# One attention's scores and P·V products issued as pairs of heads on halves of the PE array

**Trace summary.** One profiled execution on the slowest core, in us unless ns is written; L12 is line 12 of the kernel. 1 busy time (PEld: TensorE's weight loads), 2 busy tenths in 40 slices (PEclk: granted clock), 3 DMA queues, 4 the chain that ended last, 5 costly groups with the idle time before them and its releaser, 6 DMA issues. The chain is left out here.

```text
span 3005.3 us, 59527 instructions
## 1 busy us (share of the span) xinstructions
PE 2551.4 (85%) x18758; PEld 2045.9 (68%) x18758; DVE 1806.3 (60%) x5571; ACT 1271.9 (42%) x3319; POOL 603.3 (20%) x782
## 2 busy tenths in 40 slices
PE   6089999999999978979999999999620699999970
PEld 5068888788888867966777777777410588888860
DVE  4067777777777755535666666666561365555534
ACT  3034444444444424535777777777300233333310
POOL 0011111111111116003333333333107100000017
PEclk9589999999999988988999999999755799999985
DMA  5300000000000004420000000000102222222213
GB/s 161 138 25 17 14 17 13 19 13 15 17 14 17 13 5 127 140 71 15 25 19 19 19 19 19 19 20 18 43 0 75 82 70 70 70 74 82 66 36 109
DMA packets 109226, 135.52 MB, mean 45 GB/s; under 512 B 12500, under 2 KB 96508, under 8 KB 109052
## 3 DMA queue, kind: packets, MB, share of 16 engines
q1 hardware_dynamic: 96864, 114.86, 12.6%
q0 software_dynamic: 12288, 19.72, 2.3%
HBM read 96.82 MB, written 37.68 MB: 45 GB/s over the span
## 5 line engine op out<-in xcount | busy, mean ns | idle before, releaser
L388 ACT ACTIVATE a_prob<-a_prob,a_low 100x461 f32<-100x461 f32 x256 | 174.2, 680 | 587.0 <-DVE a_low L718 587.0
L1980 DVE CUSTOM_DVE_ANT_0 a_prob<-a_scores,a_mask 100x361 f32<-100x361 f32 x512 | 251.5, 528 | 93.0 <-PE a_scores L1868 74.7
L1704 ACT ACTIVATE a_prob<-a_prob,a_low 100x361 f32<-100x361 f32 x512 | 301.1, 590 | 10.3 <-DVE a_low L1980 10.3
L1884 PEld LDWEIGHTS a_pt<-ident,a_prob 100*121 100x121 f32 x1536 | 185.2, 186 | 139.3 <-issue 95.6
L586 PEld LDWEIGHTS a_o<-a_V,a_PT 116*100 116x100 f32 x2048 | 219.6, 170 | 84.5 <-issue 84.4
L1720 ACT ACTIVATE a_PT<-a_pt 121x600 f32<-121x600 f32 x256 | 172.0, 672 | 174.9 <-PE a_pt L1884 171.3
L568 PE MATMUL a_scores<-a_KT,a_QT 128*100 128x461 f32 x512 | 240.1, 550 | 0.2 <-DVE a_low L718 0.2
L1884 PE MATMUL a_pt<-ident,a_prob 100*121 100x100 f32 x1536 | 229.2, 285 | 1.6 <-ACT a_PT L1720 1.5
L1868 PE MATMUL a_scores<-a_KT,a_QT 32*100 32x361 f32 x1024 | 221.5, 510 | 5.5 <-POOL a_KT L1596 4.8
L586 PE MATMUL a_o<-a_V,a_PT 116*100 116x64 f32 x2048 | 218.5, 251 | 0.0
L718 DVE CUSTOM_DVE_ANT_0 a_prob<-a_scores,a_mask 100x461 f32<-100x461 f32 x256 | 163.1, 637 | 89.9 <-PE a_scores L568 75.0
(11 more groups left out here) (316 smaller groups left out, 6959.5 us busy)
## 6 DMA issues: line engine op xcount, KB each, us to landing
a_ctx_in<-in_ctx SPq DMA_DIRECT2D x64, 256.0 KB, 2.7
e_rows<-disp SPq DMA_DIRECT2D x24, 500.0 KB
eout<-e_y SPq DMA_DIRECT2D x96, 125.0 KB
raw_up<-in_W SPq DMA_DIRECT2D x8, 1024.0 KB, 10.2
raw_down<-in_W SPq DMA_DIRECT2D x8, 1024.0 KB, 5.3
raw_up<-in_pre SPq DMA_DIRECT2D x8, 1024.0 KB, 10.3
raw_gate<-in_gate SPq DMA_DIRECT2D x8, 1024.0 KB, 12.4
raw_down<-in_post SPq DMA_DIRECT2D x8, 1024.0 KB, 14.8
```

Source lines behind the costliest of these rows:

```text
L388: nc.scalar.activation(prob[:, h % 4, 0:SK0], prob[:, h % 4, 0:SK0], ACT.Exp, bias=low[:, h % 4:h % 4 + 1], scale=-1.0, accum_out=rsum[:, ...
L1704: nc.scalar.activation(prob[:, k % 8, 0:SC], prob[:, k % 8, 0:SC], ACT.Exp, bias=low[:, k % 8:k % 8 + 1], scale=-1.0, accum_out=rsum[:, tu ...
L1884: last = nc.tensor.transpose(pt_ps[:KC1, r, c * S:(c + 1) * S], prob[:, k % 8, c * KC1:(c + 1) * KC1], ident[:S, :S])
L1980: v.tensor_tensor_reduce(out=prob[:, k % 8, 0:SC], in0=scores_ps[SCORE_BANK[k]][:S, 0:SC], in1=mask[:, turn_of, :], scale=1.0, scalar=FLT_ ...
```

**Starting point.**

| what | value |
|---|---|
| time, median of 3 (lowest to highest) | 3009.67 us (3003.7 to 3011.57) |
| profiled execution: its time / its span | 3007.08 us / 3005.3 us |
| stretch of the first attention's loop, 75 to 1150 us: PE busy | 962.31 of 1075 us, granted clock 0.94 |
| same stretch: VectorE, ScalarE, GpSimd busy | 719.46, 418.64, 142.57 us |
| PE's waits there that the list shows: for the normalised output (L732) | 84.2 us in 2 waits, the longest 83.1 us |
| VectorE's waits for context rows from memory, before their norm (L663) | 83.5 us |
| PE's next: for the normed row (L760) | 6.8 us in 2 waits |
| VectorE copy of the transposes of P, 116x400 (L725) | 128 times, median 572 ns |
| ScalarE copy of the transposes of P, 116x400 (L395) | 128 times, median 483 ns |
| ScalarE copy of two heads' transposes in the second attention, 121x600 (L1720) | 256 times, median 672 ns |
| VectorE mask and minimum, 100x461 (L718), in the stretch | 245 times, mean 637 ns |

**Reference program.**

```python
def _L0_xattn_ref(x, latents, mask, Wq, Wkv, Wo, ...):
    xn = layernorm(x, ln_x_g, ln_x_b)            # context, 361 x 256
    ln = layernorm(latents, ln_l_g, ln_l_b)      # latents, 100 x 256
    q = ln @ Wq
    k, v = jnp.split(jnp.concatenate([xn, ln], axis=1) @ Wkv, 2, axis=-1)
    ...                                          # 8 heads
    sim = jnp.einsum('bhid,bhjd->bhij', q * scale, k) * scale
    sim = jnp.where(full_mask[:, None, None, :], sim, max_neg)
    attn = jax.nn.softmax(sim, axis=-1)          # 100 x 461 per head
    out = jnp.einsum('bhij,bhjd->bhid', attn, v)
    return layernorm(out.reshape(b, m, INNER) @ Wo, ln_o_g, ln_o_b)
x = x + _L0_xattn_ref(ctx_1024, _layernorm(x), ...)
x = x + _L0_ffn_ref(_layernorm(x), Wr, W1, W2)   # 8 experts, top 1: the routing is done batch by batch in the attention's loop
x = x + _L1_xattn_ref(...)                       # 16 heads of 16
x = x + _L1_ffn_ref(...)
```

**Change tried.**

- Q is kept as it comes, without zeros; the scores of the two heads of a pair read 64 rows each, at partitions 0 and 64.
- P·V has V as weights (64 columns) and the transposed P moving (100 columns); the two heads of a pair write partitions 0 to 63 and 64 to 127. The output so comes out transposed. What is transposed instead is the inverse of the sums, spread over 512 columns by GpSimd, and one multiply on VectorE gives the scaled transposed output.
- Scores, transposes of P (both heads into one two-bank tile) and minima are issued for a pair in every second part step; scores run two pairs ahead of the transposes. All copies of the transposes are ScalarE's, one per pair.
- The input norms run two batches ahead, the routing's choice and positions a batch later; the bias of the output norm is added to X by GpSimd ahead of time, which takes an add of VectorE away.
- The projections alternate between the two PSUM banks for keys and values.

```diff
-        QT = sb("QT", [P, 2, M0T, 2, S])
+        QT = sb("QT", [P, 2, M0T, S])
...
-        rinv = sb("rinv", [S, H0])
-        PT = sb("PT", [KC0, 2, NC0, S])
-        On = sb("On", [S, I0])
+        rinv8 = sb("rinv8", [S, H0])
+        rinv = sb("rinv", [S, I0])
+        PT = sb("PT", [KC0, 2, 2, NC0 * S])
+        RT = sb("RT", [P, M0T * S])
...
-        pt_ps = [pb(f"pt{i}", [P, NC0, P]) for i in range(2)]
-        o_ps = pb("o", [P, I0])
+        pt_ps = pb("pt", [P, 2, 512])
+        o_ps = pb("o", [P, 512])
...
-        V_BANK = (1, 1, 1, 0)
+        PAIRS = H0 // 2
+        K_BANK = (1, 0, 1, 0)
+        V_BANK = (1, 0, 1, 0)
...
+                def add_out_b(b):
+                    wait_apart(pool, lat_read, b + 1, pool_tally)
+                    nc.gpsimd.tensor_tensor(out=row(X, b), in0=row(X, b), in1=out_b[:, :], op=ALU.add).then_inc(b_added, 1)
+                def spread_sums(b):
+                    wait(pool, rT_done, b)
+                    wait_apart(pool, sums_inverted, b + 1, pool_tally)
+                    nc.gpsimd.tensor_copy(rinv[:, :].rearrange("p (h d) -> p h d", h=H0), rinv8[:, :, None].broadcast_to([S, H0, HD0])).then_inc(rinv_ready, 1)
...
+                def exp(b, turn_of, k):
+                    act.wait_ge(masked, H0 * b + k + 1)
+                    nc.scalar.activation(prob[:, k % 4, 0:SK0], prob[:, k % 4, 0:SK0], ACT.Exp, bias=low[:, k % 4:k % 4 + 1],
+                                         scale=-1.0, accum_out=rsum[:, turn_of, k:k + 1]).then_inc(exp_done, 1)
+                def exp_of_pair(b, turn_of, s, r):
+                    if s < PAIRS:
+                        exp(b, turn_of, 2 * s + r)
+                    elif is_within(b + 1):
+                        exp(b + 1, 1 - turn_of, 2 * (s - PAIRS) + r)
+                def pT_evacuate(b, s):
+                    wait(act, pv_done, PAIRS * b + s - 1)
+                    act.wait_ge(pT_done, PAIRS * b + s + 1)
+                    nc.scalar.activation(PT[:, s % 2, :, :], pt_ps[:KC0, :, 0:NC0 * S], ACT.Copy).then_inc(PT_ready, 1)
...
                 def front_step(b, turn_of, h):
+                    if h == 1:
+                        kvT_evacuate(b)
                     if h == 2:
-                        kvT_evacuate(b)
+                        kvT_round(b)
+                    if h == 3:
+                        k_evacuate(b, turn_of, 0)
                     if h == 4:
-                        k_evacuate(b, turn_of, 0)
+                        k_evacuate(b, turn_of, 1)
                     if h == 5:
-                        k_evacuate(b, turn_of, 1)
+                        k_evacuate(b, turn_of, 2)
+                        k_evacuate(b, turn_of, 3)
...
                 def body(b, turn_of):
                     for h in range(H0):
-                        if h % 2:
-                            pT_evacuate(b, h)
-                        if h == 1:
-                            k_evacuate(b, turn_of, 3)
-                        if not is_first(b) and h <= 2:
+                        if is_within(b + 1):
+                            front_step(b + 1, 1 - turn_of, h)
+                        if is_at_least(b, 1):
                             tail_step(b - 1, h)
-                        if not is_last(b):
-                            front_step(b + 1, 1 - turn_of, h)
-                        if h + LAG < H0:
-                            exp(b, turn_of, h + LAG)
-                        elif not is_last(b):
-                            exp(b + 1, 1 - turn_of, h + LAG - H0)
-                        if not is_first(b) and h > 2:
...
                 def front_step(b, h):
+                    if h == 0:
+                        z_transposes(b)
                     if h == 2:
-                        z_transposes(b)
-                    if h == 3:
                         pe.wait_ge(kvT_ready, 4 * (b + 1))
                         queries(b)
-                    if h == 4:
                         pe.wait_ge(kvT_split, DC * (b + 1))
                         keys(b, 0)
+                    if h == 3:
+                        pe.wait_ge(QT_ready, b + 1)
+                        keys(b, 1)
+                    if h == 4:
+                        pe.wait_ge(KT_ready, M0T * b + 1)
+                        keys(b, 2)
+                        pe.wait_ge(KT_ready, M0T * b + 2)
+                        keys(b, 3)
                     if h == 5:
-                        pe.wait_ge(KT_ready, M0T * b + 1)
-                        keys(b, 1)
+                        pe.wait_ge(KT_ready, M0T * b + 3)
+                        values(b, 0)
+                        pe.wait_ge(KT_ready, M0T * b + 4)
+                        values(b, 1)
                     if h == 6:
                         pe.wait_ge(V_ready, NC0 * b + 1)
-                        values(b, 1)
+                        values(b, 2)
                     if h == 7:
-                        pe.wait_ge(KT_ready, M0T * b + 2)
-                        keys(b, 2)
                         pe.wait_ge(V_ready, NC0 * b + 2)
-                        values(b, 2)
...
-                def o_transposes(b):
-                    pe.wait_ge(O_ready, b + 1)
+                def r_transposes(b):
+                    pe.wait_ge(rinv_ready, b + 1)
                     wait(pe, dest_ready, b)
                     for m in range(M0T):
-                        last = nc.tensor.transpose(oT_ps[:, m, :], On[:, m * P:(m + 1) * P], ident[:S, :S])
-                    last.then_inc(oT_done, 1)
+                        last = nc.tensor.transpose(rT_ps[:, m * S:(m + 1) * S], rinv[:, m * P:(m + 1) * P], ident[:S, :S])
+                    last.then_inc(rT_done, 1)
...
-                def score(b, turn_of, h):
-                    n = H0 * b + h
+                def score(b, turn_of, s):
+                    if s == 0:
+                        pe.wait_ge(QT_ready, b + 1)
+                    pe.wait_ge(KT_ready, M0T * b + s + 1)
+                    for r in range(2):
+                        rows = slice(r * HD0, (r + 1) * HD0)
+                        wait(pe, masked, H0 * b + 2 * s + r - 1)
+                        mm(scores_ps[r][:S, 0:SK0], QT[rows, turn_of, s, :], KT[rows, turn_of, s, :],
+                           start=True, stop=True).then_inc(scores_done, 1)
+                def score_of_pair(b, turn_of, s):
+                    if s < PAIRS:
+                        score(b, turn_of, s)
+                    elif is_within(b + 1):
+                        score(b + 1, 1 - turn_of, s - PAIRS)
+                def transposes(b, s):
+                    wait(pe, PT_ready, PAIRS * b + s)
+                    for r in range(2):
+                        k = 2 * s + r
+                        pe.wait_ge(exp_done, H0 * b + k + 1)
+                        for j in range(NC0):
+                            last = nc.tensor.transpose(pt_ps[:KC0, r, j * S:(j + 1) * S], prob[:, k % 4, j * KC0:(j + 1) * KC0], ident[:S, :S])
+                    last.then_inc(pT_done, 1)
+                def weigh(b, turn_of, s):
+                    pe.wait_ge(PT_ready, PAIRS * b + s + 1)
+                    if s == 0:
+                        pe.wait_ge(V_ready, NC0 * (b + 1))
+                        wait(pe, OT_ready, b)
+                    for j in range(NC0):
+                        for r in range(2):
+                            h = 2 * s + r
+                            last = mm(o_ps[r * HD0:(r + 1) * HD0, s * S:(s + 1) * S], V[:, turn_of, j, h * HD0:(h + 1) * HD0],
+                                      PT[:, s % 2, r, j * S:(j + 1) * S], start=(j == 0), stop=(j == NC0 - 1))
+                    last.then_inc(pv_done, 1)
+                def tail_step(b, turn_of, h):
                     if h == 0:
-                        pe.wait_ge(QT_ready, 2 * b + 2)
-                    if h % 2 == 0:
-                        pe.wait_ge(KT_ready, M0T * b + h // 2 + 1)
-                    wait(pe, masked, n - 1)
-                    mm(scores_ps[h % 2][:S, 0:SK0], QT[:, turn_of, h // 2, h % 2, :], KT[:, turn_of, h // 2, :],
-                       start=True, stop=True).then_inc(scores_done, 1)
-                def transposes(b, h):
-                    n = H0 * b + h
-                    pe.wait_ge(exp_done, n + 1)
-                    wait(pe, PT_ready[h % 2], (H0 // 2) * b + h // 2)
-                    for j in range(NC0):
-                        last = nc.tensor.transpose(pt_ps[h % 2][:KC0, j, 0:S], prob[:, h % 4, j * KC0:(j + 1) * KC0], ident[:S, :S])
-                    last.then_inc(pT_done, 1)
-                def weigh(b, turn_of, h):
-                    pe.wait_ge(PT_ready[h % 2], (H0 // 2) * b + h // 2 + 1)
-                    if h == 0:
-                        pe.wait_ge(V_ready, NC0 * (b + 1))
-                        wait(pe, O_ready, b)
-                    for j in range(NC0):
-                        last = mm(o_ps[:S, h * HD0:(h + 1) * HD0], PT[:, h % 2, j, :], V[:, turn_of, j, h * HD0:(h + 1) * HD0],
```

(244 more changed lines are left out.)

93 lines of the change are left out of this document (33 added, 60 removed).

**Effect.** The kernel now needs 2.9% more time.

The kernel became slower: 3093.86 us (3092.6 to 3096.47, four runs) against 3008.1 us, a ratio of 1.0287 with a 95% interval of 1.0269 to 1.0305. The profiled execution after took 3096.47 us at a span of 3094.7 us.

A forecast was written before the change was run, and what follows sets the result against it. PE was taken to set the first attention's pace: 30.7 us a batch less 3.9 saved plus 1.2 of waits gives 28.0; 86 us saved over 32 batches, less 14 at the start, gives 2938 us, range 2885 to 2995.

The forecast's parts named there:

- The parts of the array work side by side, 1.0 us saved a pair, 26.8 us of PE left a batch: First attention, scores and P·V of two heads: paired matmuls overlap, saving 1.0 us a pair, 3.9 us a batch.
- 1.2 us a batch of waits, for the exponential and for the split keys: First attention: transposes wait for an exponential behind the 1.85 us context copy, keys for a split; 28.0 us a batch.
- The context copy that the forecast named: ScalarE's 1.85 us copy, claimed to delay the second pair's exponential and the keys' split; part of 1.2 us a batch.
- The wait for the third batch's context begins half a batch earlier, 14 us: Loop start: third batch's norm moves into the first body, so the 83 us wait starts earlier; about 14 us lost.
- VectorE comes down to about 19 us a batch: First attention: VectorE loses four copies, half the Q copy and an add, from 22.5 us a batch, near the new pace.
- The strongest way to a loss that was named: First attention: pairwise handoffs chain the engines, 32 us a batch, 1.3 us more, kernel about 3060 us; slower overall 0.09.

**Why the prediction was wrong.**

The forecast was 2938 us, a gain of 72 us over the kernel before: PE saves 3.9 us a batch, loses 1.2 us of it to waits, and the start costs 14 us. Measured were 3093.86 us against 3008.1 us, a loss of 86 us.

**The main cause, which the forecast did not have, is one wait of PE per batch and the granted clock that PE loses behind it.** The transposes of the inverse sums of batch b wait until the routing of batch b - 1 has computed its destinations, because both use one PSUM bank. Before, that routing was done 7.4 us before these transposes (618.3 against 625.7 us in one batch). The change puts the routing's choice and positions a batch later, into the very part steps in which these transposes stand, and keeps the wait: PE idles 2.4 us in 31 batches, 74.9 us in all. Behind this hole the granted clock of PE falls from 1.00 to 0.50 (of its two levels, 2.4 and 1.2 GHz, the lower) for about 9 us in most batches; five of the 31 distances from one batch to the next show it kept at 1.00. With the wait left in but the idle time filled with three unused matmuls the kernel took 2987.72 us and the clock stayed at 1.00: the clock alone costs 106 us. With the wait cut to 0.35 us the kernel took 2968.87 us, 1.3% less than before the change: wait and clock together turn the change from a gain into a loss; cutting the wait short gave back 125 us. The narrow matmuls are not needed for such a loss: in the kernel before, a hole of 2.0 us made by moving the transposes of the output up cost 1.4 us of clock a batch too, at 3108.06 us in all. But at about the same length a hole cost that kernel half of what it cost the kernel after (1.7 against 3.6 us of clock, the former from one run), and the cause of this difference stays open.

The Trainium skill says in "TensorE: Matmul & The Clock Gate", Part 1, that the array runs at half rate by default and that activity releases it; the rows agree, with 0.50 behind most of the holes and 0.99 to 1.00 in the stretches without one.

**"The parts of the array work side by side, 1.0 us saved a pair, 26.8 us of PE left a batch": right for these matmuls, too much for the batch.** A pair's scores take 0.95 us from start to start instead of 1.56, its P·V 0.84 instead of 1.36, 1.13 us saved a pair, 4.5 us a batch (the forecast's four times 1.0 is 4.0 and not 3.9). But a batch that kept the full clock takes, without its hole, 29.88 - 2.42 = 27.46 us instead of 30.79 us: only 3.3 us saved. The transposes of P, whose time the forecast left as it was, take 3.33 us a batch instead of 2.47 now that the eight of a pair follow each other, which gives back 0.9 us; why they take longer was not tested. The Trainium skill says in "TensorEngine Tiling (Array Packing)", Tiling Modes, that different tiles can load weights and multiply in parallel; the trace agrees: two heads' scores last 1.02 us, one head's alone lasted 0.93 us.

**"1.2 us a batch of waits, for the exponential and for the split keys": wrong place, and too small; this is the term that failed.** Neither wait shows in PE's list beyond a single 0.4 us. In its place stand 2.4 us of wait for the routing and 3.6 us of lost clock, 6.0 us a batch, and the forecast had put nothing for the clock. With the wait for the routing cut short the waits of PE are 0.35 us for the routing and 1.38 us for the normalised output, whose tile the next P·V overwrites, 1.7 us a batch. That second wait belongs to the change's new way to the scaled output: ScalarE copies the transposed inverse sums only behind the 1.85 us context copy, an exponential and two more copies of the next context, and VectorE stands idle 0.70 us for that copy before it multiplies. The context copy that the forecast named is thus in the chain, but it holds up another result. So even with the wait cut short a batch takes 29.2 us and not 28.0.

**"The wait for the third batch's context begins half a batch earlier, 14 us": right.** VectorE waits 98.8 us for these rows instead of 83.5 us, 15.3 us more. What reaches PE is less: its first transposes for the output (of the normalised output before, of the inverse sums now) come 9.8 us later than before.

**"VectorE comes down to about 19 us a batch": right, and of no use.** VectorE is busy 534.22 of 900 us in the loop, before 671.77, which is 19.9 us a batch instead of 23.0; PE waits for what stands late in VectorE's order and not for its load. The strongest way to a loss that was named, handoffs between PE, VectorE and ScalarE that make a batch 32 us, had the sign right but named the pairs of scores and minima; behind the start of the loop PE shows no wait for either.

In sum, for the 31 batch distances: the shorter work of PE -3.33 x 31 = -103 us, the holes +75 us, and what is left of the measured 73 us is +102 us of clock, which agrees with the 106 us that filling the holes gave back; the later start is 10 us on top. What failed is the step from the diff to the waits of PE: each semaphore that PE waits for was not followed to the part step in which it is now set, and the clock behind a wait was put at nothing without a reason.

**What to carry to other kernels.**

When work is put off by a batch, look for every wait that names its result: a wait kept with its old count can turn from one long satisfied into the one that ends last. On an engine with no idle time, price an idle gap by the time until its clock is back and not by its length: here a gap of 2.4 us cost 6 us a batch on average. Where a wait only protects a shared bank, signal the last read of the bank and not the end of the chain behind it; then look again, for the next wait in line may be right behind.

**What the runs showed of the hardware.**

- Adding work made a kernel faster: three unused score matmuls per batch in PE's idle gap took 106 us off 3093.86 us, because the granted clock stayed at 1.00.
- The same gap of 2.4 us did not always cost the clock: one batch in five, later one in six, kept 1.00 behind it and took 29.9 us where the others took 34.2 to 34.6 us. A gap of 1.5 us cost clock in about half of the batches (one run), two of 0.35 and 1.38 us close together left the mean clock at 0.99.
- At equal length, a gap cost the kernel with whole-array matmuls less: 1.7 us of clock a batch at 2.5 us (one run), against 3.6 us at 2.4 us in the kernel with narrow ones. Which property of the work around the gap makes the difference stays open.
- Two matmuls on halves of the array side by side nearly halved the time of a pair: 0.95 us from start to start instead of 1.56 for the scores, 0.84 instead of 1.36 for P·V.
